# One-hots for an edge scatter on VectorE: one broadcast compare per group, or four compares with a per-partition scalar

## Chip, cores and metric

The kernel runs on one core of a Trainium2 chip. The metric is the device time of one execution in microseconds (us); three runs were taken of the kernel before. The profile and the trace come from one further execution with the hardware profiler on.

## The reference

The network has 12500 nodes with 128 features and 200000 edges, sorted by destination. Five times it computes a table from the nodes, takes the row of each edge's source and sums the rows by destination:

```python
h = relu(x @ node_proj_w.T + node_proj_b)
for l in range(2):                                   # sums 0 and 1
    trans = einsum('nh,tdh->tnd', h, edge_W[l])
    agg = segment_sum(trans[edge_type, src], dst)
    h = relu(gru_cell(agg, h, ...))
x = layernorm(x + h @ out_w.T + out_b)
for W, R in ((W1, R1), (W2, R2), (W3, None)):        # sums 2, 3 and 4
    agg = segment_sum((y @ W)[row] * norm, col)      # row, col: edges and self loops
    y = relu(agg + y @ R)                            # the last without R and relu
x = layernorm(x + y @ Wh + bh)
```

## The kernel before

**Phases.** The five sums are five phases. Phase 0 runs from 282 to 2300 us of the trace, phase 1 to 4495, phase 2 to 5499, phase 3 to 6455 and phase 4 to the end at 7377. A barrier of all engines stands between two phases.

**Edges.** 128 edges are a tile, four tiles a group, six groups a turn; there are 66 turns, the last with one group. For each tile POOL (GpSimd) issues one indirect DMA (L997) that gathers 128 table rows into one of 24 slots of `rows`. So POOL can run six groups ahead of PE, and before it fills a group's slots again it waits until PE has used them (`group_done`). For each group VectorE (DVE) makes four one-hot tiles of 128x128 in `onehot` (L696 in `make`): entry (edge, w) is 1 where `offset` of that edge equals w. There are two such buffers. PE multiplies the gathered rows by the one-hots (L680, four tiles into one bank), and DVE adds the bank into `sums` at the group's window (L708 in `add`). Where the window starts is read into a register by DVE's sequencer right after each one-hot (L701).

**Order on DVE.** `turn_vector` writes the order out: the one-hot of group g, then the sum of group g-1, then what `beside` gives, then the one-hot of group g+1. The one-hot of a group waits until PE has finished the group two before it. Phase 0 is a hardware loop over turns, where the turn `i` is a register; only its last turn is written out. Phases 1 to 4 are written out in full, with `i` a Python integer.

**Beside the groups.** Phase 1 builds, beside the scatter, a dense block of the adjacency for the first 4032 nodes: for each of 1919 steps DVE makes two one-hots in 16 bits with a per-partition scalar (L773 with 128 columns, L775 with 784), PE multiplies them (L745) and ScalarE (ACT) copies each finished band out (L837). `keep_near` copies the keys of the next band (L757) from a place that the sequencer reads first (L754). Phases 2 to 4 use this block: they gather only turns 36 to 65, and PE multiplies the dense block in pieces (L919) between the groups.

**Chunks.** In each phase the nodes are processed in 25 chunks of up to 512 as soon as their edges are summed (GRU, layer norm, next table). Those stages stand in the same in-order streams of PE, DVE and ACT, after the chunk's turns.

Of the kernel before, what the change touches and what calls it, by code (L numbers as in the profile page):

```python
# [14 lines left out]
P = 128  # L15


GROUP = 4
WINDOW_LOG2 = 7
WINDOW = 1 << WINDOW_LOG2  # L20
SLOTS = 24
TURN_GROUPS = SLOTS // GROUP
# [30 lines left out]
def gnn_kernel(nc, x, src, dst, edge_type, proj_w, proj_b, edge_w, gru_wih, gru_whh, gru_bih,  # L53
# [131 lines left out]
    with ExitStack() as ctx:  # L185
        def sb(name, shape, dt=F32):
            return ctx.enter_context(nc.sbuf_tensor(name, shape, dt))

        def sem(name):
            return ctx.enter_context(nc.semaphore(name))  # L190
# [4 lines left out]
        offset = sb("offset", [P, edge_tiles])  # L195
# [12 lines left out]
        window_iota = sb("window_iota", [P, WINDOW])  # L208
# [24 lines left out]
        onehot = sb("onehot", [P, 2, GROUP, WINDOW])  # L233
# [102 lines left out]
        onehot_ready = sem("onehot_ready")  # L336
# [324 lines left out]
        def turn_groups(i):  # L661

            if isinstance(i, int) and i == turns - 1:
                return [(g, 1 + (left_out if g == last_groups - 1 else 0)) for g in range(last_groups)]
            return [(g, 1) for g in range(TURN_GROUPS)]
# [20 lines left out]
        def turn_vector(dve, turn, i, degrees, beside=None):  # L686

            in_turn = turn_groups(i)
            planes = 2 if degrees else 1
            starts = {}  # L690

            def make(g, count):

                dve.wait_ge(group_done, turn * TURN_GROUPS + g + TURN_GROUPS - 1)
                tiles = offset[:, bass.ds((i * TURN_GROUPS + g) * GROUP, GROUP)]
                dve.tensor_tensor(  # L696
                    onehot[:, g % 2, :, :],
                    tiles.rearrange("p (t a) -> p t a", a=1).broadcast_to([P, GROUP, WINDOW]),
                    window_iota[:, :].rearrange("p (a w) -> p a w", a=1).broadcast_to([P, GROUP, WINDOW]),
                    ALU.is_equal).then_inc(onehot_ready, count)  # L700
                starts[g] = dve.snap(dve.value_load(group_rows[32:33, bass.ds(i * TURN_GROUPS + g, 1)],  # L701
                                                    min_val=0, max_val=nodes))

            def add(g, count):
                dve.wait_ge(group_done, turn * TURN_GROUPS + g + TURN_GROUPS + 1)
                dve.wait_ge(sums_added, turn * TURN_GROUPS + g + 2)
                to = sums[:, 0:planes, bass.ds(starts[g], WINDOW)]
                dve.tensor_tensor(to, to, bank[:, g % 2, 0:planes * WINDOW].rearrange(  # L708
                    "p (a w) -> p a w", a=planes), ALU.add).then_inc(sums_added, count)

            for g, count in in_turn:
                make(g, count)
                if g >= 1:
                    add(*in_turn[g - 1])
                if beside:
                    beside(g)
            add(*in_turn[-1])
# [1074 lines left out]
```

## Time and profile before

| what | value |
|---|---|
| median of 3 runs | 7401.3 us (7400.77 to 7413.89) |
| the profiled execution's own time | 7379.37 us |
| its span in the trace | 7377.5 us |
| PE busy | 5695.7 us (77%) |
| POOL busy | 5120.0 us (69%) |
| DVE busy | 3024.9 us (41%) |
| one-hots, L696 | 1307, 889.3 us in all, 686 ns each |
| indirect DMAs, L997 | 5228; 979 and 969 ns each by table |

Busy times are unions of the instructions' intervals. On DVE an instruction often starts before the end of the one in front of it, so that the time from start to start, and not the duration, is what one costs in a packed stream.

### The profile page before, as it was taken

Reading aid. Unit: us, or ns where it says so; the run is one execution under the profiler, and the core shown is the slowest. Engines: PE = TensorE matmul, PEld = TensorE weight load, DVE = VectorE, ACT = ScalarE, POOL = GpSimd, SP = SyncE. Lnnn points to the kernel's source line nnn. Section 1 sums busy time; section 2 is a strip of 40 time slices with the busy share of each in tenths; the row PEclk is TensorE's granted clock in tenths of the full one; section 3 lists DMA queues with packets and bytes.
Section 4 is the critical chain, followed back from the end, with each engine's and each line's share of the span. In section 5 each row is a group of like instructions: output and inputs, shape, how many; then the busy total and the mean of one; then the engine's idle time right before and its main releaser. Section 6 shows DMA issues by size and latency. Waiting matters only on the chain. (4 is left out here: it accounts for less than half of the span.)

```text
span 7377.5 us, 87001 instructions
## 1 busy us (share of the span) xinstructions
PE 5695.7 (77%) x26411; PEld 3442.7 (47%) x26411; DVE 3024.9 (41%) x8732; ACT 971.8 (13%) x1887; POOL 5120.0 (69%) x5246
## 2 busy tenths in 40 slices
PE   8776777777777777777777777898878888788887
PEld 3344444444444444444444444454544545445454
DVE  2122222223234768778777774222231222312334
ACT  5200000001111012223333331000000000000000
POOL 0477777777775777777766665776667767677776
PEclk9755556667777889889999897998979999899998
DMA  7422222323333223334444334787757777577775
GB/s 247 154 53 54 67 67 81 95 83 107 98 109 100 77 86 100 111 113 137 129 127 132 123 120 153 221 259 237 235 176 226 241 236 224 168 230 232 231 240 155
DMA packets 730954, 1112.76 MB, mean 151 GB/s; under 512 B 103248, under 2 KB 558395, under 8 KB 722339
## 3 DMA queue, kind: packets, MB, share of 16 engines
q1 hardware_dynamic: 554019, 661.98, 27.9%
q0 software_dynamic: 167296, 342.96, 17.2%
q10 hardware_dynamic: 9216, 102.76, 3.5%
q8 instruction: 195, 3.19, 0.2%
q14 instruction: 228, 1.87, 0.1%
HBM read 815.74 MB, written 291.56 MB: 150 GB/s over the span
## 5 line engine op out<-in xcount | busy, mean ns | idle before, releaser
L997 POOL DMA_INDIRECT rows<-type_table,idx x3128 | 3062.3, 979 | 1144.0 <-issue 927.2
L680 PE MATMUL bank<-onehot,rows 128*128 128x128 f32 x10456 | 2098.8, 335 | 905.8 <-DMA rows<-type_table,idx 488.8
L997 POOL DMA_INDIRECT rows<-conv_table,idx x2100 | 2034.6, 969 | 834.9 <-issue 601.7
L680 PEld LDWEIGHTS bank<-onehot,rows 128*128 128x128 f32 x10456 | 1688.7, 225 | 1352.2 <-DMA rows<-type_table,idx 778.6
L919 PE MATMUL bank<-sums 128*128 128x512 bf16 x7056 | 1669.1, 390 | 18.8 <-DVE sums L941 10.5
L708 DVE TENSOR_TENSOR sums<-sums,bank 128x128 f32 (+1 forms) x1307 | 426.0, 326 | 3037.0 <-PE bank L680 2999.2
L745 PE MATMUL bank<-sums 128*128 128x392 bf16 x3838 | 896.5, 353 | 275.9 <-ACT sums L837 217.7
L919 PEld LDWEIGHTS bank<-sums 128*128 128x128 bf16 x7056 | 706.5, 100 | 798.0 <-issue 96.8
L696 DVE TENSOR_TENSOR onehot<-offset,window_iota 128x512 f32<-128x512 f32 x1307 | 889.3, 686 | 27.2 <-issue 23.7
L775 DVE TENSOR_SCALAR sums<-sums 128x784 bf16<-128x784 f16 x1919 | 841.5, 439 | 0.4 <-issue 0.2
L745 PEld LDWEIGHTS bank<-sums 128*128 128x128 bf16 x3838 | 358.3, 102 | 715.2 <-DVE sums L775 371.2
L837 ACT CAST sums<-bank 128x392 bf16<-128x392 f32 x1008 | 440.4, 489 | 1284.1 <-PE bank L745 1282.2
L773 DVE TENSOR_SCALAR sums<-sums 128x128 bf16<-128x128 f16 x1919 | 513.2, 267 | 64.5 <-PE bank L745 61.1
L1084 PE MATMUL bank<-edge_wt,nodes_region 128*128 128x512 f32 (+1 forms) x784 | 379.5, 634 | 43.6 <-ACT nodes_region L1096 43.6
L1242 ACT ACTIVATE nodes_region<-bank,rz_bias 128x512 f32<-128x512 f32 (+1 forms) x100 | 62.2, 673 | 1822.6 <-PE bank L1231 1822.6
L675 PE MATMUL bank<-onehot,ones_bf 128*128 128x128 bf16 x1564 | 212.0, 275 | 114.8 <-DVE onehot L696 111.2
L1084 PEld LDWEIGHTS bank<-edge_wt,nodes_region 128*128 128x128 f32 (+1 forms) x784 | 149.9, 199 | 263.6 <-issue 133.9
L1630 ACT ACTIVATE nodes_region<-sums 128x512 f32<-128x512 f32 (+1 forms) x50 | 31.0, 619 | 1786.2 <-DVE sums L1636 1786.2
L1096 ACT COPY nodes_region<-bank 128x512 f32<-128x512 f32 x392 | 226.5, 584 | 131.5 <-PE bank L1084 130.4
L675 PEld LDWEIGHTS bank<-onehot,ones_bf 128*128 128x128 bf16 x1564 | 158.5, 127 | 165.2 <-DVE onehot L696 138.4
L1231 PE MATMUL bank<-sums,gru_wt 128*128 128x512 f32 (+1 forms) x300 | 210.5, 793 | 11.5 <-issue 9.5
L1215 POOL MEMSET sums<- 128x12628 f32 x1 | 10.6, 10621 | 256.2 <-DVE offset L624 256.2
(157 smaller groups left out, 2254.5 us busy)
## 6 DMA issues: line engine op xcount, KB each, us to landing
sums<-strip_dram SPq DMA_DIRECT2D x168, 1792.0 KB
sums<-split_dram SPq DMA_DIRECT2D x156, 672.0 KB
strip_dram<-sums ACTq DMA_DIRECT2D x64, 1568.0 KB
type_table<-nodes_region SPq DMA_DIRECT2D x194, 512.0 KB, 3.0
rows<-type_table,idx POOLq DMA_INDIRECT x3128
rows<-conv_table,idx POOLq DMA_INDIRECT x2100
split_dram<-sums SPq DMA_DIRECT2D x72, 384.0 KB, 3.0
state_in<-state_dram SPq DMA_DIRECT2D x96, 256.0 KB, 4.1
```

Of the source, the lines that this page charges most:

```text
L675: pe.matmul(bank[:, g % 2, WINDOW:2 * WINDOW], ones_bf16[:, :], onehot_bf16[:, g % 2, t, :], start=(t == 0), stop=(t == GROUP - 1))
L680: mm = pe.matmul(bank[:, g % 2, 0:WINDOW], rows[:, k, :], onehot[:, g % 2, t, :], start=(t == 0), stop=(t == GROUP - 1))
L696: dve.tensor_tensor(onehot[:, g % 2, :, :], tiles.rearrange("p (t a) -> p t a", a=1).broadcast_to([P, GROUP, WINDOW]), window_iota[:, :].r ...
L708: dve.tensor_tensor(to, to, bank[:, g % 2, 0:planes * WINDOW].rearrange("p (a w) -> p a w", a=planes), ALU.add).then_inc(sums_added, count)
L745: mm = pe.matmul(bank[:, 4 + b, 0:half], row_hot[:, t % HOT_BUFS, :], column_hot[:, t % HOT_BUFS, b * half:(b + 1) * half], start=(n == 0) ...
L773: dve.tensor_scalar(row_hot[:, t % HOT_BUFS, :], column_iota[:, 0:P], float(P * j), of[:, 0:1], ALU.add, ALU.is_equal)
L775: dve.tensor_scalar(column_hot[:, t % HOT_BUFS, :], column_iota[:, :], of[:, 1:2], None, ALU.is_equal).then_inc(build_hot, 1)
L837: act.copy(strip_buf[:, q, b * half_blocks:(b + 1) * half_blocks, at:at + BAND], bank[:, 4 + b, 0:half_blocks * BAND].rearrange("p (c w) - ...
L919: mm = pe.matmul(bank[:, 4 + b, 0:ns * STRIP].rearrange("p (s w) -> p s w", w=STRIP), split_in[0:k_rows, q, ci, part, :], strip_in[0:k_row ...
L997: pool.indirect_dma_start(rows[:, k, :], None, gathered[number], bass.IndirectOffsetOnAxis(ap=idx[:, at:at + 1], axis=0)).then_inc(row_lan ...
L1084: pe.matmul(bank[0:n, type_bank(j, h, pairs), :], left[:, q, at:at + n], edge_wt[:, layer, h * CHUNK:(h + 1) * CHUNK], start=True, stop=Tr ...
L1096: act.copy(wide[0:n, j, half * CHUNK:(half + 1) * CHUNK], bank[0:n, type_bank(j, half, pairs), :]).then_inc(out_sem, 1)
```

## The change

Where `i` is an integer, `make` issues four `tensor_scalar` compares instead of one `tensor_tensor`: each compares `window_iota` (128 columns) with one column of `offset` as a per-partition scalar and writes one 128x128 tile of the one-hot. The last of the four raises the semaphore. Where `i` is a register, the code stays as it was. This touches all groups of phases 1 to 4 (391, 175, 175 and 175) and the one group of phase 0's last turn, 917 in all. The dense part is not touched.

```diff
                 dve.wait_ge(group_done, turn * TURN_GROUPS + g + TURN_GROUPS - 1)
-                tiles = offset[:, bass.ds((i * TURN_GROUPS + g) * GROUP, GROUP)]
-                dve.tensor_tensor(
-                    onehot[:, g % 2, :, :],
-                    tiles.rearrange("p (t a) -> p t a", a=1).broadcast_to([P, GROUP, WINDOW]),
-                    window_iota[:, :].rearrange("p (a w) -> p a w", a=1).broadcast_to([P, GROUP, WINDOW]),
-                    ALU.is_equal).then_inc(onehot_ready, count)
+                if isinstance(i, int):
+                    for t in range(GROUP):
+                        at = (i * TURN_GROUPS + g) * GROUP + t
+                        op = dve.tensor_scalar(onehot[:, g % 2, t, :], window_iota[:, :], offset[:, at:at + 1], None,
+                                               ALU.is_equal)
+                    op.then_inc(onehot_ready, count)
+                else:
+                    tiles = offset[:, bass.ds((i * TURN_GROUPS + g) * GROUP, GROUP)]
+                    dve.tensor_tensor(
...
                 starts[g] = dve.snap(dve.value_load(group_rows[32:33, bass.ds(i * TURN_GROUPS + g, 1)],
```

## Rows read from the trace of the kernel before

**Rows 1.** Stretches: start:end, us, busy (x instructions) by engine, PEclk, DMA, GB/s.

```profile
2300.00:3100.00 800.00, 562.58 (x2732) 340.85 (x2733) 566.05 (x1962) 130.01 (x272) 606.22 (x610) 0.84 0.29 88
3100.00:4450.00 1350.00, 993.97 (x5071) 592.05 (x5072) 1056.93 (x3707) 442.49 (x908) 927.98 (x928) 0.91 0.40 127
4495.00:5499.00 1004.00, 825.40 (x4188) 496.66 (x4186) 276.85 (x583) 40.50 (x68) 674.21 (x700) 0.89 0.71 219
5499.00:6455.00 956.00, 795.87 (x4096) 475.53 (x4096) 252.75 (x517) 29.86 (x50) 676.20 (x700) 0.91 0.71 220
6455.00:7377.00 922.00, 763.63 (x3948) 453.54 (x3948) 273.34 (x758) 7.62 (x26) 684.16 (x700) 0.91 0.71 218
```

**Rows 2.** Waits in 2300:3100: who waited for whom, us in all, times, longest.

```profile
PE bank L680 <- DMA rows<-type_table,idx: 131.7, 129, 9.7
DVE sums L708 <- PE bank L680: 97.3, 56, 6.5
POOL rows L997 <- PE bank L680: 10.7, 9, 8.2
```

**Rows 3.** Waits in 3100:4450, columns as before.

```profile
POOL rows L997 <- PE bank L680: 157.8, 60, 18.7
PE bank L680 <- DMA rows<-type_table,idx: 4.1, 5, 1.8
DVE sums L708 <- PE bank L680: 2.5, 3, 1.7
```

**Rows 4.** DVE's timeline at 3898 us: start, duration, line, operation, shapes.

```profile
3898.09 0.68 DVE L696 TENSOR_TENSOR onehot<-offset,window_iota 128x512 f32<-128x512 f32 x1
3898.69 0.27 DVE L708 TENSOR_TENSOR sums<-sums,bank 128x128 f32 x1
3898.89 0.24 DVE L773 TENSOR_SCALAR sums<-sums 128x128 bf16<-128x128 f16 x1
3899.05 0.41 DVE L775 TENSOR_SCALAR sums<-sums 128x784 bf16<-128x784 f16 x1
```

**Rows 5.** The chain that ended last, by line: in 4120:4495, then in 6455:7378.

```profile
by line: PE bank L745 13.8%; issue 12.7%; PE bank L1231 11.8%; DVE sums L775 8.6%; PE bank L680 8.3%; DVE sums L773 5.4%; POOL rows L997 4.5%; PE bank L1507 3.9%; ACT sums L837 3.7%; PE bank L1505 3.5%; DVEq L754 2.9%; DVEq L701 2.7%; DVE o
by line: POOL rows L997 39.9%; PE bank L919 16.8%; issue 14.0%; DMA rows<-conv_table,idx 9.4%; PE bank L680 7.3%; DMA out<-nodes_region 1.6%; DVE stat L1455 1.4%; DVE nodes_region L1467 1.3%; DVE nodes_region L1451 1.1%; DVE nodes_region L1
```

**Rows 6.** DVE's timeline, packed runs: start, union of the run, line, shapes, count.

```profile
47.11 6.37 DVE L555 TENSOR_SCALAR sums<-sums 128x504 bf16<-128x504 f32 x16
3943.80 1.11 DVE L1467 TENSOR_SCALAR nodes_region<-nodes_region,moments,rstd 128x128 f32<-128x128 f32 x4
5494.51 0.36 DVE L1390 CAST sums<-nodes_region 128x128 bf16<-128x128 f32 x2
```

**Rows 7.** Line L696 alone in 3100:4450: DVE busy (x), PEclk, DMA share, GB/s.

```profile
3100.00:4450.00 1350.00, 158.06 (x233) 0.91 0.40 127
```

**Rows 8.** Line L997 in 6455:7377: count, duration ns min/median/max, first and last start.

```profile
L997 POOL DMA_INDIRECT rows<-conv_table,idx x700: 940/944/1544, 6455.4 to 7354.8; - x175
```

**Rows 9.** Timelines of POOL, then of DVE, at 2347 to 2350 us.

```profile
2347.14 0.94 POOL L997 DMA_INDIRECT rows<-type_table,idx  x1 [0.30 <-issue]
2348.39 1.03 POOL L997 DMA_INDIRECT rows<-type_table,idx  x1 [0.30 <-issue]
2349.72 1.49 POOL L997 DMA_INDIRECT rows<-type_table,idx  x1 [0.30 <-issue]
...
2348.39 0.41 DVE L775 TENSOR_SCALAR sums<-sums 128x784 bf16<-128x784 f16 x1
2349.72 0.68 DVE L696 TENSOR_TENSOR onehot<-offset,window_iota 128x512 f32<-128x512 f32 x1
```

**Rows 10.** Waits of PE and POOL: two of 4495:5499, then one of 6455:7377.

```profile
POOL rows L997 <- PE bank L680: 68.5, 52, 17.8
PE bank L680 <- DVE onehot L696: 42.8, 18, 5.9
PE bank L680 <- DVE onehot L696: 28.5, 17, 2.5
```

More of the change, by code:

```diff
@@ L694, in make @@
                 dve.wait_ge(group_done, turn * TURN_GROUPS + g + TURN_GROUPS - 1)
-                tiles = offset[:, bass.ds((i * TURN_GROUPS + g) * GROUP, GROUP)]
-                dve.tensor_tensor(
-                    onehot[:, g % 2, :, :],
-                    tiles.rearrange("p (t a) -> p t a", a=1).broadcast_to([P, GROUP, WINDOW]),
-                    window_iota[:, :].rearrange("p (a w) -> p a w", a=1).broadcast_to([P, GROUP, WINDOW]),
-                    ALU.is_equal).then_inc(onehot_ready, count)
+                if isinstance(i, int):
[7 more added lines that the diff above has]
+                    dve.tensor_tensor(
+                        onehot[:, g % 2, :, :],
+                        tiles.rearrange("p (t a) -> p t a", a=1).broadcast_to([P, GROUP, WINDOW]),
+                        window_iota[:, :].rearrange("p (a w) -> p a w", a=1).broadcast_to([P, GROUP, WINDOW]),
+                        ALU.is_equal).then_inc(onehot_ready, count)
                 starts[g] = dve.snap(dve.value_load(group_rows[32:33, bass.ds(i * TURN_GROUPS + g, 1)],
```

## The prediction

> **What bounds the kernel now.** The share of busy time says little here (DVE 41% overall), so I read the five phases apart, and phase 1 in two halves. Phases 1 to 4 are touched, 2300 to 7377 us.
>
> First half of phase 1 (2300 to 3100): POOL paces. Its 610 gathers keep it busy for 606 of 800 us [rows 1], and each is followed by 0.30 us of issue [rows 9]: 606 + 610 x 0.30 = 789. PE waits 132 us for gathered rows, DVE 97 us for PE, and POOL only 11 us for PE [rows 2].
>
> Second half (3100 to 4450): the picture turns. PE waits 4 us for rows, DVE 2.5 us for PE, but POOL 158 us for PE to give slots back [rows 3]. DVE is busy 1057 of 1350 us [rows 1], and beside the groups its stream is packed: each instruction starts before the one in front has ended [rows 4]. What is left idle lies in the chunk stages between, where there are no one-hots. So here DVE's stream is the bound: whatever is added to it between two chunk stages comes later at the next one, and POOL's 158 us show that nothing slower takes over.
>
> Phases 2 and 3: PE with its dense block. POOL waits 68.5 us in phase 2 for slots [rows 10]; phase 3 looks alike [rows 1]. Phase 4: POOL again, with 39.9% of the chain, and 14% issue [rows 5]. DVE is busy for under a third of each of the three [rows 1].
>
> **The change, part by part.** The sum is made against the profiled execution's own 7379.4 us; the median of the runs, 7401.3, lies 22 us (0.3%) above it. I add the sum to the median. About 0.2%, 15 us, is what a measurement of this kernel can tell from no change.
>
> *Price of a one-hot on DVE.* The old one takes 0.60 us of the packed stream, from the start of L696 to the start of L708 [rows 4]. The trace has no single-scalar compare of 128 f32 columns into f32. From below: L773, 128 columns of 2 bytes with a per-partition scalar, holds the stream for 0.16 us [rows 4]. From above: L1467, 128 columns of f32 with two such scalars, takes 1.11 us for four, 0.28 each with the tail [rows 6]; the cast L1390, without a scalar, 0.18 [rows 6]. I take a value near L773, for it has the same width and the same one scalar. L773 and L775 last 0.24 and 0.41 us for 128 and 784 columns [rows 4], so a column of 2 bytes costs 0.26 ns; at twice that for 4 bytes, 128 columns cost 0.03 us more: 0.20 in all. This can be tried on L555 (504 columns of f32, one scalar): 0.16 + 0.03 + 376 x 0.52 ns = 0.39, times 16 = 6.2, beside 6.37 with the tail [rows 6]. So four compares take 0.80 us, 0.20 more than before; the ends are 4 x 0.16 - 0.60 = +0.04 and 4 x 0.28 - 0.60 = +0.52. Three more instructions per group are issued; L773 and L775 follow each other at 0.16 us, so issue is not slower than execution, and I cost it at nothing.
>
> The Trainium skill, "VectorE: DVE Perf Modes", section "The TRN2 errata", gives 58 cycles plus the columns over the mode's speed-up. By it the four compares (in its twofold mode) would take about 0.51 us against 0.59 for the old one, and the sum would be negative; that is a rival below, and the rows of L555 and L1467 speak against it.
>
> *Second half of phase 1.* 233 one-hots [rows 7] x 0.20 = **+47 us** (ends +9 and +121). Behind the compares on DVE stand the sum of the group before (L708), the reading of the window's start and the build steps L773 and L775, for which PE's L745 waits; all move by the same 0.20 us per group.
>
> *POOL's calls.* A gather takes 944 ns in the median and 1544 at most [rows 8]. The long ones meet the old compare: the call at 2349.72 starts with an L696 and takes 1.49 us, about until that has ended and its own work is then done [rows 9]. A call that runs beside the packed scalar compares of the build takes 1.03 [rows 9], 0.09 more than the 0.94 of an undisturbed one. So the two-tensor compare holds POOL up for its whole length, and a run of short single-tensor ones lets it in between. In the first half of phase 1 there is one compare to four calls: 152 x 0.60 us over 800 us is 11% of the time, 70 meetings of 610, each 0.30 us on average: 21 us, of the 606 - 610 x 0.944 = 30 us that the calls there are over the median. With four short ones, 93 meetings (0.80 us each) at 0.04 (half of 0.09) cost 4. So **-17 us**, all of it kept since POOL paces there and PE's 132 us of waiting for rows give room. The ends: the whole 30 us gone, or POOL shut out for whole trains (93 x 0.40 = 37, +16). DVE's extra 0.20 us x 152 = 30 us lie under its 97 us of waiting [rows 2]; without that cover they would count.
>
> The Trainium skill, "SBUF — State Buffer", section "Who interferes with whom", says that a two-port `tensor_scalar` holds the port pair shared with GpSimd exclusively for the instruction, and that the other side blocks fully. By it the new form blocks POOL's descriptor work too; the trace agrees for the old compare, and shows only 0.09 us beside the build's compares.
>
> *Phase 4.* By the same working the 684 - 700 x 0.944 = 23 us over the median are nearly all meetings with the compare (80 x 0.30 = 24). New: 106 x 0.04 = 4, so 19 us off POOL. With 54% of the chain on POOL and issue at least 10 of them show, at most 19; I take 15. PE waits 17 times for a one-hot [rows 10]; each comes 0.20 later: +3. Together **-12 us**.
>
> *Phases 2 and 3.* PE paces; only the first quarter of each, before dense work starts, gains about 3 us from POOL. 18 waits of PE for one-hots in phase 2 [rows 10] x 0.20 = +4, and as many in phase 3. **0** each (ends -10 and +8). The rest of the longer trains lies under DVE's idle time. Phase 0's last group: nothing.
>
> Sum: 47 - 17 - 12 + 0 = **+18 us**: 7397 against 7379.4, and 7419 against the median.
>
> **Rivals.**
> 1. *Hidden in phase 1, won at POOL (faster).* In 4120:4495 the chain goes more through PE (L745, L1231, L680: 34%) than through DVE's L775 and L773 (14%) [rows 5]. If PE and ACT set the pace there, only about one one-hot in five counts: +9 - 17 - 12 = -20, **7381**. It decides once fewer than some 70 of the 233 carry their 0.20 us. Against it: DVE's packed stream and 2.5 us of waiting for PE.
> 2. *POOL shut out for whole trains (much slower).* Then 47 + 16, phase 4 gets 106 x 0.40 - 23 + 3 = +22, and the first quarters of phases 2 and 3 +7 each: +99, **7500**. Against it: the 1.03 of rows 9.
> 3. *The price is L1467's (0.28).* 121 - 17 - 12 + 7 = +99, **7500**. Against it: L1467 has two scalars, and L555 fits 0.20.
> 4. *Four compares are quicker than one*, as with an overhead so small that they take 0.51 us: 233 x -0.09 = -21, with -17, -15 and no later one-hots: -53, **7348**. This is the page's rule above. Against it: L555's 0.39 spacing.
> 5. *The terms cancel (no change).* If two thirds of the 47 count because waits in the chunk stages take up the rest: +31 - 17 - 12 = +2, **7403**.
>
> **How the numbers follow.** Forecast 0.60, rivals 0.15, 0.10, 0.05, 0.04 and 0.06. The forecast's own range is 7400 to 7440, and its centre is just past the bound of 15 us: 0.37 of the 0.60 is slower, 0.22 the same. With rivals 2 and 3 slower: 0.52. Same: 0.22 + 0.04 of rival 1 + 0.06 = 0.32. Faster: 0.16. The range takes in the forecast and rivals 1 and 5, and leaves out most of the others: 7376 to 7450.
>
> **What would show it.** Right: four compares of about 0.28 us, starts 0.20 apart; the stretch of the build from the turn (3100) to the end of phase 1 about 47 us longer, with DVE still packed; gathers in phase 4 at 0.95 us mean instead of 0.977; phase 4 about 12 us shorter, phases 2 and 3 within 8 us. Wrong: DVE waiting for PE beside the build (rival 1); gathers longer than before in phase 4 (rival 2); starts 0.25 or more apart (rival 3), or under 0.15 (rival 4).

## Result: 0.6% faster, and the 47 us forecast for phase 1 did not come

The kernel after takes **7356.66 us** (median of 10 runs, 7348.79 to 7365.72) where the one before takes 7399.64 beside it (10 runs, 7378.86 to 7413.89): ratio 0.9942, 95% interval 0.993 to 0.9954, so 43 us or 0.46 to 0.70% **faster**. The forecast was 7419 us, in a range of 7376 to 7450, and slower the likeliest sign. The profiled execution took 7348.41 us, 31 us less than the one before; the mean granted clock is 0.826 in both.

One count ahead of this was off: a hardware loop of one iteration hands its body a plain integer too, and phase 0 has six chunks of one turn. So 953 groups changed (3812 compares), 36 more in phase 0 than told.

The page of the kernel after, its totals by engine and the groups of the changed lines (L696 is now L698 and, in the old form, L703; L708 is L715, L745 L752, L757 L764, L775 L782, L837 L844, L997 L1004):

```profile
span 7346.1 us, 89855 instructions
...
PE 5687.9 (77%) x26411; PEld 3427.8 (47%) x26411; DVE 3201.7 (44%) x11591; ACT 972.3 (13%) x1887; POOL 5044.3 (69%) x5246
...
L1004 POOL DMA_INDIRECT rows<-conv_table,idx x2100 | 1996.2, 951 | 862.5 <-issue 604.4
...
L698 DVE TENSOR_SCALAR onehot<-window_iota,offset 128x128 f32<-128x128 f32 x3812 | 851.0, 303 | 1.3 <-DVE sums L715 0.2
L703 DVE TENSOR_TENSOR onehot<-offset,window_iota 128x512 f32<-128x512 f32 x354 | 243.9, 689 | 24.9 <-issue 22.4
```

DVE is busy for 177 us more than before, POOL for 76 us less, and the kernel is faster: nearly all of DVE's longer one-hots lies beside something, while part of POOL's shorter calls, in the first half of phase 1 and in phase 4, shows in the time.

The kernel after by stretch, columns as in [rows 1]:

```profile
2296.00:3100.00 804.00, 572.01 (x2836) 343.06 (x2837) 611.39 (x2499) 136.14 (x286) 609.59 (x625) 0.86 0.30 90
3100.00:4440.00 1340.00, 986.87 (x5012) 582.07 (x5011) 1075.65 (x4333) 436.46 (x894) 896.83 (x919) 0.91 0.40 126
4480.00:5485.00 1005.00, 822.17 (x4186) 493.71 (x4185) 310.69 (x1110) 40.53 (x68) 664.09 (x700) 0.89 0.71 219
5485.00:6440.00 955.00, 799.69 (x4096) 478.25 (x4096) 288.61 (x1040) 29.89 (x50) 664.32 (x700) 0.90 0.71 220
6440.00:7347.00 907.00, 760.04 (x3948) 455.34 (x3948) 312.40 (x1284) 7.62 (x26) 667.75 (x700) 0.91 0.72 221
```

For 700 gathers POOL now needs 664 to 668 us where it needed 674 to 684 [rows 1]. These stretches are cut by hand, so the lengths are better taken between marks that both traces have: the instruction with which DVE begins a phase, and in phase 1 the sums (L708, L715) behind its first 150 and its first 378 groups.

| us in the trace | forecast | before | after | difference |
|---|---|---|---|---|
| phase 0 | 0 | 2018.3 | 2015.5 | -2.8 |
| phase 1, first 150 groups | -17 | 811.9 | 794.5 | **-17.4** |
| phase 1, next 228 groups | **+47** | 1337.2 | 1339.7 | **+2.5** |
| phase 1, rest | 0 | 89.6 | 92.3 | +2.7 |
| phase 2 | 0 | 960.4 | 961.9 | +1.5 |
| phase 3 | 0 | 956.0 | 955.8 | -0.2 |
| phase 4 | -12 | 922.7 | 905.7 | **-17.0** |

One row fails, by 44.5 us. DVE's timeline of the kernel after, in the build (start, duration, line, operation, shapes), shows that it is not the price:

```profile
3941.42 0.92 DVE L698 TENSOR_SCALAR onehot<-window_iota,offset 128x128 f32<-128x128 f32 x4
3942.26 0.28 DVE L715 TENSOR_TENSOR sums<-sums,bank 128x128 f32 x1
3942.45 0.24 DVE L780 TENSOR_SCALAR sums<-sums 128x128 bf16<-128x128 f16 x1
```

From the start of the four to the next instruction it is 0.84 us; over all 3812 compares the starts inside a group lie 0.196 us apart in the median and 0.201 in the mean. In [rows 4] the same step was 0.60. So DVE's stream did get about 0.2 us more per group, as forecast, and the half is not longer. The waits of that half (who waited for whom, us in all, times, longest):

```profile
POOL rows L1004 <- PE bank L680: 180.3, 56, 17.9
PE bank L752 <- ACT sums L844: 159.2, 236, 0.7
...
PE bank L680 <- DVE onehot L698: 116.7, 20, 6.3
...
DVE sums L764 <- issue: 37.1, 38, 1.8
PE bank L752 <- DVE sums L782: 30.8, 46, 0.7
```

and five lines of the same view of the kernel before, in 3100:4450, that [rows 3] leave out:

```profile
PEld bank L745 <- DVE sums L775: 263.8, 293, 1.3
PE bank L745 <- ACT sums L837: 161.6, 240, 0.7
...
PE bank L680 <- DVE onehot L696: 112.8, 19, 6.3
...
DVE sums L757 <- issue: 57.1, 58, 2.3
...
PE bank L745 <- DVE sums L775: 32.5, 50, 0.7
```

PE waited for ACT's copies 240 times before and 236 times after. Its weight loads for the build (PEld) waited 264 us for DVE, but a load overlaps the matmuls in front of it: the matmuls themselves waited only 32.5 us for that. The 19 waits for an edge one-hot are those at the end of a chunk's stages. And DVE was not packed throughout: before L757, whose place its sequencer reads first (L754), it idled for 57 us with nothing ahead of it but its own issue; 37 are left.

In phase 4 the gathers are short, and PE waits less for late rows (the line of L1004 in that phase, then a wait of the kernel before in 6455:7377, then two of the kernel after in 6440:7347):

```profile
L1004 POOL DMA_INDIRECT rows<-conv_table,idx x700: 940/944/1435, 6441.0 to 7323.6; - x175
```

```profile
PE bank L680 <- DMA rows<-conv_table,idx: 69.9, 77, 10.6
```

```profile
PE bank L680 <- DMA rows<-conv_table,idx: 53.8, 64, 10.4
...
PE bank L680 <- DVE onehot L698: 34.4, 17, 2.8
```

The median is the 944 ns of [rows 8], so what went are the long calls. PE waits 16 us less for rows, and 6 us more for one-hots (28.5 before [rows 10]).

### The profile page after: what moved, and what is told of

It reads as the page before. It is cut to its first block and busy times, and to the rows that moved or that the text cites. A ratio compares the mean times of both kernels' runs of the same rounds, so it can differ in the third digit from the quotient of the medians.

```text
span 7346.1 us, 89855 instructions
## 1 busy us (share of the span) xinstructions
PE 5687.9 (77%) x26411; PEld 3427.8 (47%) x26411; DVE 3201.7 (44%) x11591; ACT 972.3 (13%) x1887; POOL 5044.3 (69%) x5246
## 3 DMA queue, kind: packets, MB, share of 16 engines
q0 software_dynamic: 167296, 342.96, 17.4%
## 5 line engine op out<-in xcount | busy, mean ns | idle before, releaser
L1004 POOL DMA_INDIRECT rows<-type_table,idx x3128 | 3025.1, 967 | 1161.8 <-issue 926.7
L1004 POOL DMA_INDIRECT rows<-conv_table,idx x2100 | 1996.2, 951 | 862.5 <-issue 604.4
L715 DVE TENSOR_TENSOR sums<-sums,bank 128x128 f32 (+1 forms) x1307 | 425.6, 326 | 2892.9 <-PE bank L680 2858.7
L752 PE MATMUL bank<-sums 128*128 128x392 bf16 x3838 | 890.7, 350 | 271.8 <-ACT sums L844 215.3
L698 DVE TENSOR_SCALAR onehot<-window_iota,offset 128x128 f32<-128x128 f32 x3812 | 851.0, 303 | 1.3 <-DVE sums L715 0.2
L782 DVE TENSOR_SCALAR sums<-sums 128x784 bf16<-128x784 f16 x1919 | 833.4, 434 | 0.1
L752 PEld LDWEIGHTS bank<-sums 128*128 128x128 bf16 x3838 | 353.0, 102 | 711.2 <-DVE sums L782 389.3
L844 ACT CAST sums<-bank 128x392 bf16<-128x392 f32 x1008 | 440.4, 489 | 1267.7 <-PE bank L752 1265.7
L703 DVE TENSOR_TENSOR onehot<-offset,window_iota 128x512 f32<-128x512 f32 x354 | 243.9, 689 | 24.9 <-issue 22.4
```

What stands on the lines that cost most here:

```text
L698: op = dve.tensor_scalar(onehot[:, g % 2, t, :], window_iota[:, :], offset[:, at:at + 1], None, ALU.is_equal)
L752: mm = pe.matmul(bank[:, 4 + b, 0:half], row_hot[:, t % HOT_BUFS, :], column_hot[:, t % HOT_BUFS, b * half:(b + 1) * half], start=(n == 0) ...
L782: dve.tensor_scalar(column_hot[:, t % HOT_BUFS, :], column_iota[:, :], of[:, 1:2], None, ALU.is_equal).then_inc(build_hot, 1)
L844: act.copy(strip_buf[:, q, b * half_blocks:(b + 1) * half_blocks, at:at + BAND], bank[:, 4 + b, 0:half_blocks * BAND].rearrange("p (c w) - ...
L1004: pool.indirect_dma_start(rows[:, k, :], None, gathered[number], bass.IndirectOffsetOnAxis(ap=idx[:, at:at + 1], axis=0)).then_inc(row_lan ...
```

## The experiments

**Theory A**: in the second half of phase 1 PE and ACT set the pace, and DVE's 0.2 us per group lie in its idle time; the gain is POOL's. **Theory B**: DVE's stream is the bound as forecast, and something else gave the 47 us back in the same half (shorter gathers, or chunk stages). For telling them apart I cut the time of 234 groups with build (six of them ahead of the half's first mark) into 19 stretches, each from the first one-hot behind a chunk's stages to the end of the last sum ahead of the next chunk's, and the chunk stages between. The runs of e1 to e5 and e9 are single executions; how far traces of one kernel differ is told with e9 and in the last experiment. Below, the sum of the windows view over the 19 stretches of the kernel before, then of the one after (length, busy time by engine; the means per stretch follow):

```profile
sum 947.26, PE 731.50 PEld 442.44 DVE 864.14 ACT 306.04 POOL 689.41; mean PE 38.50 PEld 23.29 DVE 45.48 ACT 16.11 POOL 36.28
```

```profile
sum 949.05, PE 731.06 PEld 436.08 DVE 898.78 ACT 307.98 POOL 685.34; mean PE 38.48 PEld 22.95 DVE 47.30 ACT 16.21 POOL 36.07
```

DVE's busy time grew by 34.6 us. Its idle time fell from 83.1 (947.26 - 864.14) to 50.3, which takes 32.8 of them, and the length grew by the other 1.8. The chunk stages took 393 and 395 us.

Counted from start to start, the one-hots held DVE for 144.3 us before and for 192.9 after: 48.6 more, as the 47 of the forecast has it. DVE's busy time grew by less because its other instructions there held it for 14 us less, above all the build's wide compares (1206 of L775, 437.9 us, then of L782, 427.1). The other traces repeat that, 437.4 to 438.6 us with the old form in this half and 427.1 to 428.9 with the new; why is open.

**Less on DVE.** One compare of 512 columns with the scalar of the group's first tile.

```diff
-                    for t in range(GROUP):
-                        at = (i * TURN_GROUPS + g) * GROUP + t
-                        op = dve.tensor_scalar(onehot[:, g % 2, t, :], window_iota[:, :], offset[:, at:at + 1], None,
-                                               ALU.is_equal)
-                    op.then_inc(onehot_ready, count)
+                    at = (i * TURN_GROUPS + g) * GROUP
+                    dve.tensor_scalar(
+                        onehot[:, g % 2, :, :],
+                        window_iota[:, :].rearrange("p (a w) -> p a w", a=1).broadcast_to([P, GROUP, WINDOW]),
+                        offset[:, at:at + 1], None, ALU.is_equal).then_inc(onehot_ready, count)
```

> All groups of phases 1 to 4 get one tensor_scalar over 512 columns with the first tile's scalar; the other three tiles' offsets are left out. It should hold DVE's stream for about 0.16 + 0.03 + 384 x 0.52 ns = 0.39 us, half of the four compares. Theory A (PE, with its waits for ACT's copies, paces the second half of phase 1, and DVE had room): the edge stretches of that half keep 4.05 us per group. Theory B (DVE's stream paces it, and the new form gave DVE back elsewhere what it cost): 4.05 - 0.41 = about 3.65 us per group, some 90 us less. At POOL: if one single-tensor instruction holds POOL up for its whole length, phase 4's gathers take about 944 + 10 ns on average; if POOL gets in during it, 946 to 950.

Measured: 7374.52 us. The compare holds the stream for 0.40 us in the median, half of the four. Its 19 stretches:

```profile
sum 949.37, PE 727.89 PEld 441.35 DVE 824.12 ACT 305.61 POOL 684.37; mean PE 38.31 PEld 23.23 DVE 43.37 ACT 16.08 POOL 36.02
```

DVE is busy for 75 us less than after, and the stretches are as long, to 0.3 us (the whole half takes 1358.0 us, since the chunk stages took 412). DVE's stream is not their bound, and B falls: under it they would be about 90 us shorter (234 x 0.4).

**More on DVE.** The same four compares once more, into a spare tile.

```diff
+                    for t in range(GROUP):
+                        at = (i * TURN_GROUPS + g) * GROUP + t
+                        dve.tensor_scalar(spare[:, g % 2, t, :], window_iota[:, :], offset[:, at:at + 1], None, ALU.is_equal)
                     for t in range(GROUP):
```

> The four compares of each group of phases 1 to 4 are made a second time into a spare buffer ahead of the ones that count: about 0.8 us more on DVE per group. Theory A: DVE's visible idle time beside the groups of the second half of phase 1 (0.21 us per group left in the changed kernel) and some hidden waits are used up first, so the stretches grow by 0.3 to 0.6 us per group, from 4.05 to about 4.5 (70 to 140 us). Theory B: the whole 0.8, 4.85 us per group, +187 us. Phases 2 to 4: within 15 us of the changed kernel each, as DVE has room there.

Measured: 7588.23 us; the half takes 1499.0 us. Its 19 stretches:

```profile
sum 1100.27, PE 778.24 PEld 427.82 DVE 1083.25 ACT 315.57 POOL 779.28; mean PE 40.96 PEld 22.52 DVE 57.01 ACT 16.61 POOL 41.01
```

Now DVE is busy for 1083 of 1100 us and is the bound. The 234 x 0.80 = 187 us added make the stretches 151 us longer, a little more than the 70 to 140 expected under A; most of the other 36 went into idle time, which fell from 50 to 17. So the bound that I forecast exists, by that difference some 36 us of DVE work beyond the kernel after; the change itself stopped short of it. Phases 2 and 3 missed the expected 15 us: they take 981.5 and 979.5 us, 20 and 24 more than after (phase 4 916.0, 10 more), so DVE's room there has an end too.

**Less on ACT.** L844 copies 4 blocks of 8 columns instead of all 49, in the kernel after (e3) and in the one before (e4, where it is L837). Both also zero the two strip buffers once at the start of phase 1, instead of one of them; the diff leaves that out.

```diff
-                    act.copy(strip_buf[:, q, b * half_blocks:(b + 1) * half_blocks, at:at + BAND],
-                             bank[:, 4 + b, 0:half_blocks * BAND].rearrange("p (c w) -> p c w", w=BAND)).then_inc(build_out, 1)
+                    act.copy(strip_buf[:, q, b * half_blocks:b * half_blocks + 4, at:at + BAND],
+                             bank[:, 4 + b, 0:4 * BAND].rearrange("p (c w) -> p c w", w=BAND)).then_inc(build_out, 1)
```

> The changed kernel, with ACT copying only 4 of 49 blocks of each half band (the rest of the dense block is left out), so that PE waits less for a free bank. Theory A: PE's 156 us of waiting for ACT in the second half of phase 1 shrink by a third or more, and the stretches get shorter until DVE's stream is the pace: about 3.85 us per group (4.05 before). Theory B: they stay at 4.05.

> The kernel before the change, with the same shortened copies of ACT (the rest of the dense block is left out). Theory A: with PE freed, DVE's stream sets the pace and the old compare's 0.2 us show: about 3.65 us per group, 0.2 below the run with the four compares. Theory B: 4.05, and no difference between the two.

Measured: 7296.29 and 7316.55 us; the half takes 1284.1 and 1267.7 us instead of 1339.7 and 1337.2. The stretches of e3, then of e4:

```profile
sum 935.93, PE 760.65 PEld 434.77 DVE 897.18 ACT 99.04 POOL 676.72; mean PE 40.03 PEld 22.88 DVE 47.22 ACT 5.21 POOL 35.62
```

```profile
sum 923.68, PE 754.97 PEld 443.11 DVE 856.75 ACT 98.63 POOL 683.33; mean PE 39.74 PEld 23.32 DVE 45.09 ACT 5.19 POOL 35.96
```

ACT's copies did pace: freed of two thirds of them, both halves are shorter, by 56 and 70 us, 42 of each in the chunk stages (353 and 351 us). Inside the stretches the gain is smaller than I expected, 13 us in e3 and 24 in e4. PE's own time in the 19 stretches shows where the rest went (waits counted inside the stretches alone):

| PE, us | before | after | old form, less on ACT (e4) | new form, less on ACT (e3) |
|---|---|---|---|---|
| length | 947.3 | 949.0 | 923.7 | 935.9 |
| busy | 731.5 | 731.1 | 755.0 | 760.6 |
| waits for ACT's copies | 152.8 | 155.7 | 90.7 | 104.0 |
| waits for the build's one-hots | 33.2 | 31.5 | 17.5 | 4.6 |
| waits for the edges' one-hots | 14.1 | 18.4 | 17.7 | 48.8 |
| waits for gathered rows | 4.1 | 4.0 | 26.8 | 7.6 |
| build matmuls begun, of 2412 | 2301 | 2302 | 2365 | 2379 |

In the first two columns PE's work and its waits for ACT make up 884 and 887 us, and its waits for DVE 47 and 50: the change cost PE 2.6 us of waiting for DVE, and the stretches are 1.8 longer. With ACT out of the way three things come back. PE begins 64 and 77 more build matmuls inside the stretches, which otherwise fall into the chunk stages, and is busy for 23 and 30 us more; how much of that is the moved work and how much the clock I have not told apart (the granted clock over the stretches, weighted by length, fell from 0.941 to 0.922 and from 0.946 to 0.934, most of the time the upper of its two levels, 1.2 and 2.4 GHz). In the new form PE waits 30 us more for the edges' one-hots, in the old form 4, so some of DVE's 47 us show. And in the old form it waits 23 us more for rows. In all the old form is ahead by 12 us in the stretches and by 16 in the half. So A has a limit of its own: the cover is ACT's copies, and it is nearly used up.

**The kernel before, a second time.** No edit, to see how far two traces of one kernel differ.

> The kernel before, unchanged, once more, for the spread of its phases. Its profiled execution lay 20 us under the median of its runs. Theory A (the change is worth the 31 us that the two traces show, and the rest of the 43 us between the medians is spread): its phases 1 to 4 come within 10 us of the first trace each. Theory C (the new form also takes something out of phase 1 that the first trace by chance did not show): phase 1 is 10 to 25 us longer than the 2239 of the first trace.

Measured: 7396.23 us, 17 us more than the first trace. Its first half of phase 1 takes 811.1 us, its second 1344.5, its phase 4 921.4; the 19 stretches take 948.4, the chunk stages between 399. So the stretches and phase 4 repeat to 1.3 us in these two traces. The stages do not: over all traces with ACT whole they take 393 to 412 us, in no order that follows the change. Phase 1 in all is 2249.9 us, 11 more than in the first trace, just where theory C begins. But with the traces of the last experiment C gets no support: the old form takes 2238.7, 2249.9 and 2260.2 us in phase 1, the new 2226.5, 2239.8 and 2242.9, which is 13 apart in the mean and 12 in the first pair. That the traces differ by 31 us and the medians by 43 is spread: the first trace lies 20 us under its kernel's median, that of the kernel after 8.

**Four short compares of two tensors.** Is POOL's gain from the shortness or from the form?

```diff
-                        op = dve.tensor_scalar(onehot[:, g % 2, t, :], window_iota[:, :], offset[:, at:at + 1], None,
-                                               ALU.is_equal)
+                        op = dve.tensor_tensor(onehot[:, g % 2, t, :], offset[:, at:at + 1].broadcast_to([P, WINDOW]),
+                                               window_iota[:, :], ALU.is_equal)
```

> Four compares per group as in the change, but each a tensor_tensor of 128 columns with both inputs in SBUF. On DVE 128 columns at one a cycle: starts 0.21 us apart, 0.83 us per group. Theory D (what relieves POOL is that each instruction is short, so that it gets in between two of them): phase 4's gathers take 950 to 957 ns on average, phase 4 about 906 us. Theory E (it is the form: two tensors in SBUF shut POOL out for the whole train): 975 to 990 ns and phase 4 over 920 us.

Measured: 7388.07 us; phase 4 takes 917.8 us and its gathers 973 ns in the mean, between D and E and nearer to E. On DVE they cost nearly the same as the four of the change, with starts 0.202 us apart:

```profile
L698 DVE TENSOR_TENSOR onehot<-offset,window_iota 128x128 f32<-128x128 f32 x3812 | 845.0, 283 | 1.3 <-DVE sums L715 0.2
```

POOL in phase 4, with one-tensor compares of 512 columns (e1) and with two-tensor ones of 128 (e5), to set beside the 684.16 of [rows 1] and the 667.75 after:

```profile
6455.00:7372.00 917.00, 673.01 (x700) 0.90 0.72 220
```

```profile
6461.00:7386.00 925.00, 681.18 (x700) 0.90 0.71 218
```

The next table takes each gather that starts while a one-hot is being made (between the start of the group's first compare and the end of its last), and its time over the median 944 ns:

| phase 4 | meetings | over 944 ns, in all | each |
|---|---|---|---|
| before: one, two tensors, 512 columns | 76 | 20.1 us | 264 ns |
| e1: one, scalar, 512 columns | 63 | 6.4 us | 101 ns |
| e5: four, two tensors, 128 columns | 126 | 15.3 us | 121 ns |
| after: four, scalar, 128 columns | 108 | 1.8 us | 17 ns |

In three more traces the first row is 258 to 278 ns (e4, e8, e9), in four more the last is 11 to 17 (e3, e6, e7, e10). In phase 4 each of the two helps, and only both together bring POOL's whole gain. For e5 that does not hold everywhere: in phases 2 and 3 its meetings cost 37 ns each, so there the shortness brings most of the gain by itself, and in the first half of phase 1 178 ns (286 before). What tells those phases apart I do not know.

**By phase.** The new form everywhere, in phase 0 too (e6); in phases 2 to 4 alone (e7); in phase 1 alone (e8); everywhere but in phase 1 from turn 25 on (e10). The edit puts another condition in the place of this one (`by_tile` is true for the phases named, in e6 there is no condition); in phase 0 of e6 and e10 the address of the scalar comes from the loop's register:

```diff
-                if isinstance(i, int):
+                if by_tile:
```

> The change for all groups, those of phase 0's loop too, with the column of offset addressed by a register. Phase 0 is paced by POOL, and its gathers take 958 ns on average against 944 undisturbed. Expected: 947 to 950 ns, phase 0 shorter by 1563 x 0.01 = about 15 us, the whole 7341 us in the median. If the register in the scalar's address costs DVE or its sequencer time: phase 0 unchanged, 7357, as DVE has over 1000 us of room there.

> Four compares in phases 2 to 4 alone, the old compare in phases 0 and 1. By the traces these phases give about 20 us (17 of them phase 4): a median about 20 below that of the kernel before. If the medians of the whole change (43 below) and of phase 1 alone (7 below) are taken at their word: 36 below. Phase 4 by itself: about 906 us, its gathers at 950 to 955 ns.

> Four compares in phase 1 alone, the old compare in phases 0 and 2 to 4. By the two traces phase 1 gives 12 us and phase 4 17: 7388 against 7400 in the median. If phase 1 gives what the medians show beyond phase 4 (theory C): about 7374. If phase 1 costs time, as I forecast: over 7400.

> Four compares everywhere, phase 0 too, except in phase 1 from turn 25 on (the second half), which keeps the old compare. If the new form costs nothing in that half, as its constant 4.05 us per group says: the same as the run with the four compares everywhere (50 us below the kernel before), within 5 us. If it costs the 5 to 10 us that phase 1 alone seems to give back there: that much faster.

| new form in | us | ratio to before, 95% |
|---|---|---|
| phases 1 to 4 (the change, 10 runs) | 7356.66 | 0.993 to 0.9954 |
| all phases (e6, 4 runs) | 7349.99 | 0.9919 to 0.9952 |
| phases 2 to 4 (e7, 8 runs) | 7373.09 | 0.9946 to 0.9972 |
| phase 1 (e8, 10 runs) | 7389.25 | 0.9974 to 0.9999 |
| all but the second half of phase 1 (e10, 4 runs) | 7342.21 | 0.9889 to 0.9944 |

The parts add up within their intervals: 0.41% for phases 2 to 4 and 0.13% for phase 1, together 0.54 of the 0.58%. Each part also keeps to its own phases: e7 has phase 4 at 904.0 us and its first half of phase 1 at 811.5; e8 has 923.2 and 794.7. With these traces each form stands several times (us):

| | old form | new form |
|---|---|---|
| phase 1, first 150 groups | 811.9, 811.1, 811.5 | 794.5, 798.9, 794.7, 793.8 |
| phase 1, next 228 groups | 1337.2, 1344.5, 1354.4, 1350.4 | 1339.7, 1346.5, 1354.6 |
| phase 4 | 922.7, 921.4, 923.2 | 905.7, 906.3, 904.0, 904.5 |

(Old: before, e9, then e7 in phase 1 or e8 in phase 4, and e10 in the second half. New: after, e6, then e8 in phase 1 or e7 in phase 4, and e10.) The first and the last row part clearly. The second spreads by 17 and 15 us and has the same mean, 1347: the 47 us are not there. In e6 phase 0 takes 2005.2 us, 10 less than after; 15 less and 7341 us in all were expected. e10 is the fastest by its median, but its interval overlaps those of e6 and of the change, and its stretches in the second half take 954.5 us with the old form, no less than the 949.0 with the new. So leaving that half out brings nothing that I could show; e6 and e10 beat the kernel before, and neither is told apart from the kernel after.

## Why the prediction was wrong

- **The price on DVE was right**: four compares at 0.80 us, 0.20 apart, read from a neighbour of the same width and the same one per-partition scalar. The slope for wider ones was right too: one compare of 512 columns takes 0.396 us (e1), 0.52 ns for each column over 128. That falsifies rival 3 (0.28) and rival 4 (0.51 us for the four). The figure of the Trainium skill, "VectorE: DVE Perf Modes", section "The TRN2 errata", by which they would have been quicker than the one, does not hold for this form; the starts 196 ns apart decide.
- **First half of phase 1, -17: right, -17.4, the size in part by luck.** POOL paced, and its meetings with one-hots went from 17.4 us to 3.5, where the forecast had 21 and 4. But its first 600 calls got shorter by 12.3 us in all (596.5 to 584.2); the rest of the 17 is about 3 us less waiting for PE and 2 less issue, which the sum did not have. DVE's added work lay under its idle time as forecast: that fell from 234 to 193 us, its waits for PE before L708 from 97.3 to 83.8.
- **Phases 2 and 3, 0 each: right** (+1.5 and -0.2), though POOL has 10 and 12 us less to do in each: PE paces, and POOL's waits for PE grew from 68.5 to 77.2 in phase 2.
- **Phase 4, -12: the mechanism right, the size low.** It gained 17.0, and 15 to 19 between any trace of the one form and any of the other. Of POOL's relief I let 15 of 19 us show and charged 3 for later one-hots; POOL's 16.4 us (684.16 to 667.75) came through whole. PE does wait 6 us more for one-hots, twice the 3, but 16 less for rows.
- **The step that failed is the 47 us for the second half of phase 1.** It said that DVE's stream is the bound there, since [rows 4] are packed and PE and DVE hardly wait in [rows 3], and that whatever is added between two chunk stages comes later at the next. [rows 4] are four instructions out of stretches in which DVE idles 83 us of 947; [rows 3] hold no line on what PE waits for besides gathered rows, where the view had 161.6 us for ACT, and none on DVE's 57.1 us before L757; and POOL's 158 us show that PE is later than POOL, not that nothing is slower than DVE. What the runs show in its place: of the 48.6 us that the one-hots hold DVE longer, 14 came back as shorter instructions beside them, 33 went into its idle time, and 2 into the length; half the compare does not shorten the stretches at all (e1), twice the compare does lengthen them (e2), and a smaller copy on ACT shortens the half (e3, e4).
- **Rival 1 was the right picture** (PE and ACT set the pace there; decided once fewer than 70 one-hots carry their 0.20). By the 2.5 us, about 12 of 233 did, and 2.5 us is within what traces of one kernel differ by. It had the right evidence, the chain with 34% on PE against 14% on L775 and L773 [rows 5], and got a chance of 0.15, because I gave one tight microsecond of DVE more weight than the share of a chain. With the measured terms in its sum, 2.5 - 17.4 - 17.0, it comes to -31.9; the traces differ by -31.0. Its own 7381 was 24 us too slow all the same. Nearest to the result came rival 4's 7348, with a price that the starts refute: its number is chance.
- **Rival 2, POOL shut out for whole trains, is refuted**: 17 ns per meeting. The rule of the Trainium skill, "SBUF — State Buffer", section "Who interferes with whom", by which a two-port `tensor_scalar` excludes GpSimd fully for its length, would make a meeting with instructions 0.20 us apart cost about 100 ns on average (an estimate from that rule and the measured spacing). The runs show 17, and the two-tensor compare as the one that holds POOL up most. That the trace agrees with this rule for the old compare, as the prediction has it, was misread: the old compare has two tensors and is no `tensor_scalar`.

## What to carry to other kernels

Before an engine is called the bound of a stretch, sum its idle time over the whole stretch and read every wait of the engine that follows it, those for third engines above all; a packed microsecond on a timeline is not a packed stretch. Then cost an addition only beyond the idle time that it can fill (here 83 us, of which e2 left 17 empty, against 47 of added work). Where one engine's descriptor work is seen to take longer beside another's instruction, several short one-tensor instructions can be worth more than one long two-tensor one, though they take longer themselves.

## What the runs showed of the hardware that was not expected

- A gather that POOL starts beside a one-hot compare on DVE takes, in phase 4, 264 ns more in the mean beside one two-tensor compare of 512 columns, 101 beside a one-tensor compare of the same size, and 17 beside four one-tensor compares of 128 columns.
- From 128 to 512 f32 columns the time to the next start goes from 196 to 396 ns for a compare with a per-partition scalar (0.52 ns a column), and from 202 to 601 for one of two tensors (1.04 ns a column): at 128 columns the two forms cost the same, at 512 the scalar form costs two thirds.
- A per-partition-scalar compare of 128 f32 columns lasts 281 ns in the median, but the next of its kind starts after 196; with two tensors it lasts 283 and the next starts after 202.
